# The first span of a rule-sorted token stage in tiles of 32 slots and four column groups, with the second span's sorting and groups moved later

## What was changed

Tiles of the first span have 32 slots instead of 64, and a group's 16 tiles fill four column groups of TensorE's array, 32 columns each, so that the product of a group lies in 128 partitions and 256 columns of PSUM; the second span keeps tiles of 64 slots, in two column groups, with the same shape of product. The first span has 9 groups instead of 15. Gathers are issued in fours (at the start eight, four and two) with a wait for their landing; the last six of the second span come after `bring(0, 0)`, and `bring(0, 1)` moves from among the second span's loads to the place ahead of its scatters. On VectorE, `look` for chunks 8 to 15 moves between the copies of the first span's groups, `look` for chunks 16 to 23 stands right after them, and `look` for chunks 24 to 31, `starts` and the first `slots` of the second span move to step (-2, 9); the other two `slots` are cut into pieces, one behind each score maximum. The counting matmuls move to the same step. The second span's groups stand at steps (0, 6) to (0, 10), four to a step, instead of (-1, 14) to (0, 6). The projections of sequences 2 and 3 move from (0, 14) and (1, 5) to (1, 1) and (1, 8). Lines left out rename and size buffers, and pass the span's tile size to `starts`.

```diff
@@ -53,12 +53,15 @@
-    TS = 64
-    SHIFT = 6
-    GT = 512 // TS
     FIRST = 2 * J
     SPAN = ((0, FIRST), (FIRST, NC))
-    NG = [-(-(NR + ((hi - lo) * 128 - 1) // TS) // GT) for lo, hi in SPAN]
+    TS = (32, 64)
+    SHIFT = (5, 6)
+    FIXED = (32, 76)
+    LEFT = (4, 24)
+    NG = (9, 19)
+    for (lo, hi), ts, left, ng, fixed in zip(SPAN, TS, LEFT, NG, FIXED):
+        assert left + ((hi - lo) * 128 - 1) // ts <= 4 * ng and fixed * (128 // ts - 1) + left == NR
...
-        y_out = sb("y_out", [TS, 4, GT * D])
+        y_out = sb("y_out", [128, 4, 4 * D])
...
@@ -243,15 +246,15 @@
                     + [("down", f + 1, p) for p in range(NE // 2)]
                     + [("back", f, 2), ("fold", f, 2 + J), ("back", f, 3), ("fold", f, 3 + J)])
 
-        R_AT = [(-1, 14), (-1, 15)] + [(0, g // 3) for g in range(18)]
+        R_AT = [(0, 6 + g // 4) for g in range(20)]
 
         def x_at(nb):
 
-            return {1: (0, 2), 2: (0, 13)}.get(nb, (nb - 2, XT))
+            return {1: (0, 2), 2: (1, 0), 3: (1, 6)}.get(nb, (nb - 2, XT))
 
         def proj_at(nb):
 
-            return {1: ((0, 2), (0, 2), (0, 3), (0, 3)), 2: ((0, 14), (0, 14), (0, 15), (0, 15))}.get(
+            return {1: ((0, 2), (0, 2), (0, 3), (0, 3)), 2: ((1, 1), (1, 1), (1, 2), (1, 2)), 3: ((1, 8), (1, 9), (1, 10), (1, 11))}.get(
                 nb, [(nb - 2, k) for k in PROJ])
 
         def aux_at(b, k):
@@ -275,7 +278,7 @@
                 todo.append(("rt", b - 1, 0))
             if k == GATE and 0 <= b - 2 < B:
                 todo.append(("gate", b - 2, 0))
-            if k == MT[0] and 0 <= b + 1 < B:
+            if (b, k) == (-1, 11) or k == MT[0] and 0 <= b < B - 1:
                 todo.append(("mt", b + 1, 0))
             if k in VO_STEPS and 0 <= b - 1 < B:
                 todo.append(("vo", b - 1, VO_STEPS.index(k)))
-            eng.dma_start(ys[i][g - BASE[i]], y_out[:, g % 4, :].rearrange("m (h n) -> m h n", h=2)).then_inc(y_out_sem[i][g % 4], 16)
+            eng.dma_start(ys[i][g - BASE[i]], y_out[:, g % 4, :]).then_inc(y_out_sem[i][g % 4], 16)
...
@@ -542,18 +545,27 @@
                     pool.wait_ge(S["pv_done"], 16 * (b + 1 - XAR))
                 nc.gpsimd.tensor_copy(xa[:, b % XAR, :, 1:D], xn[:, b % XNR, :, 0, 1:D]).then_inc(S["xa_ready"], 1)
 
-            fetch(range(FIRST + 10))
+            def fetch_four(c0, c1):
+
+                fetch(range(c0, c1))
+                pool.wait_ge(e_got[(c1 - 1) // QC], 16 * ((c1 - 1) % QC + 1))
+
+            fetch_four(0, FIRST)
+            fetch_four(FIRST, FIRST + 4)
+            fetch_four(FIRST + 4, FIRST + 6)
             pool.wait_ge(S["zeroed_0"], 16 * 3)
             place(0, range(FIRST))
-            for c in range(FIRST + 10, NC):
-                fetch((c,))
-                if c % 4 == 3:
-                    pool.wait_ge(e_got[c // QC], 16 * (c % QC + 1))
+            fetch_four(FIRST + 6, FIRST + 10)
+            fetch_four(FIRST + 10, FIRST + 14)
+            fetch_four(FIRST + 14, FIRST + 18)
             nc.gpsimd.memset(xa[:], 1.0).then_inc(S["xa_set"], 1)
             pool.wait_ge(S["xa_set"], 1)
             for g in range(NG[0] - 4, NG[0]):
                 store_sent(pool, g)
             bring(0, 0)
+            fetch_four(FIRST + 18, FIRST + 22)
+            fetch_four(FIRST + 22, NC)
+            bring(0, 1)
             pool.wait_ge(S["zeroed_1"], 16 * 4)
             place(1, range(FIRST, FIRST + 2 * QC))
             values(0)
@@ -564,8 +576,6 @@
                     if n >= NE_IN // 2:
                         pool.wait_ge(S["eT_ps"], PAIRS[n - NE_IN // 2][-1] + 1)
                     load_pair(pool, n)
-                if n == NP0 + 2:
-                    bring(0, 1)
                 for g in PAIRS[n - AHEAD] if n >= NP0 + AHEAD else ():
                     pool.wait_ge(S["y_ok"], g + 1)
                     store_group(pool, g)
-                            nc.scalar.copy(y_out[:, ab % 4, :], ring(a)[0:TS, :]).then_inc(S["y_ok"], 1)
+                            nc.scalar.copy(y_out[:, ab % 4, :], ring(a)[:, 0:4 * D]).then_inc(S["y_ok"], 1)
...
@@ -773,16 +783,30 @@
                 link(V.tensor_tensor(same[:, :, w - QC:w], same[:, :, w - QC:w], earlier, ALU.mult))
                 yield
                 link(V.tensor_reduce(rank[:, c0:c1], same[:, :, 0:w], AX.X, ALU.add))
-                link(V.tensor_copy(rule_i[:, c0:c1], rf))
-
-            cum, tot = bank[4][:, 0:NR], bank[5][:, 0:NR]
+                at_, a_, b_ = home[:, c0:c1], slot_i[:, 10, :], slot_i[:, 9, :]
+                if i:
+                    link(V.tensor_copy(at_, rf))
+                    link(V.tensor_scalar(b_, at_, 2, 9, ALU.logical_shift_right, ALU.logical_shift_left))
+                    link(V.tensor_scalar(a_, at_, 3, None, ALU.bitwise_and))
+                    link(V.tensor_tensor(b_, a_, b_, ALU.bitwise_or))
+                    link(V.tensor_scalar(a_, at_, float(FIXED[1]), float(-512 * NG[1] - 256), ALU.is_ge, ALU.mult))
+                    link(V.scalar_tensor_tensor(at_, a_, 256.0, b_, ALU.add, ALU.add))
+                else:
+                    link(V.tensor_scalar(at_, rf, 32.0, None, ALU.add))
+                    link(V.tensor_scalar(a_, at_, 96, 2, ALU.bitwise_and, ALU.logical_shift_left))
+                    link(V.tensor_scalar(b_, at_, 28, 7, ALU.bitwise_and, ALU.logical_shift_left))
+                    link(V.tensor_tensor(b_, a_, b_, ALU.bitwise_or))
+                    link(V.tensor_scalar(at_, at_, 3, None, ALU.bitwise_and))
+                    link(V.tensor_tensor(at_, at_, b_, ALU.bitwise_or))
+
             more, ends, first, key = (cnt[:, i, :] for i in range(4))
 
             def starts(i):
 
                 dve.wait_ge(S["ranked"], i + 1)
+                cum, tot = bank[4 - 4 * i][:, 0:NR], bank[5 - 4 * i][:, 0:NR]
                 link(V.tensor_scalar(cnt_i[:, 0, :], tot, 1.0, -1.0, ALU.max, ALU.add))
-                link(V.tensor_scalar(cnt_i[:, 1, :], cnt_i[:, 0, :], SHIFT, None, ALU.logical_shift_right))
+                link(V.tensor_scalar(cnt_i[:, 1, :], cnt_i[:, 0, :], SHIFT[i], None, ALU.logical_shift_right))
                 link(V.tensor_copy(more, cnt_i[:, 1, :]))
                 link(V.tensor_tensor_scan(ends, more, zero_nr[:], 0.0, ALU.add, ALU.add))
                 link(V.tensor_tensor(first, ends, more, ALU.subtract))
...
-                link(V.tensor_scalar(hi, tile_, 2, 8, ALU.logical_shift_right, ALU.logical_shift_left))
-                link(V.tensor_tensor(two, hi, at_in, ALU.bitwise_or))
...
+                yield
+                link(V.tensor_scalar(at_in, both, TS[i] - 1, 2, ALU.bitwise_and, ALU.logical_shift_left))
+                link(V.scalar_tensor_tensor(k, nth, float(LEFT[i] - 1), ahead, ALU.add, ALU.add))
+                link(V.tensor_scalar(dyn, k, 2, 9, ALU.logical_shift_right, ALU.logical_shift_left))
+                yield
+                link(V.tensor_scalar(low, k, 3, None, ALU.bitwise_and))
+                link(V.tensor_tensor(dyn, dyn, low, ALU.bitwise_or))
+                link(V.tensor_tensor(gap, dyn, at_, ALU.subtract))
+                yield
+                link(V.scalar_tensor_tensor(base, nth, 1.0, gap, ALU.min, ALU.mult))
+                link(V.tensor_tensor(base, base, at_, ALU.add))
+                V.tensor_tensor(pos[:, c0:c1], base, at_in, ALU.bitwise_or).then_inc(S["pos_ok"], 1)
                 dve.wait_ge(S["pos_ok"], q + 1)
 
             def tile_rules(i):
@@ -824,9 +854,8 @@
 
             run(look(0, 0))
             starts(0)
-            slots(0, 0)
+            run(slots(0, 0))
             tile_rules(0)
-            run(look(1, 1))
             dve.wait_ge(S["w_h"], 3)
             V.tensor_tensor(wqk_l[:].rearrange("p o n -> p (o n)"), wqk_f,
                             wqk_h[:].rearrange("p o n -> p (o n)").bitcast(F32), ALU.subtract).then_inc(S["w_ok"], 1)
@@ -837,17 +866,15 @@
                 V.tensor_tensor(vo_blk[r, :, hh, :], vo_blk[r, :, hh, :], vo_row0[r, :, :], ALU.subtract).then_inc(S["w_ok"], 1)
             V.tensor_scalar(gi[:], ramp_f[:, 0:NE], 1000.0, None, ALU.add).then_inc(S["w_ok"], 1)
 
-            later = chain(look(1, 2), look(1, 3))
+            later = look(1, 1)
             for g in range(NG[0]):
                 dve.wait_ge(S["y_ps"], g + 1)
                 store_sent(dve, g - 4)
-                V.tensor_copy(y_out[:, g % 4, :], bank[2 + g % 2][0:TS, :]).then_inc(S["y_ok"], 1)
-                if 5 <= g < 9 or g >= 11:
+                V.tensor_copy(y_out[:, g % 4, :], bank[2 + g % 2][:, 0:4 * D]).then_inc(S["y_ok"], 1)
+                if g >= 3:
                     next(later, None)
             run(later)
-            starts(1)
-            slots(1, 1)
-            slots(1, 2)
+            run(look(1, 2))
 
             def layernorm(b, done):
 
@@ -934,19 +961,22 @@
 
             gating = iter(())
             norms = []
-            N_AT = {1: (0, 0), 2: (0, 10), 3: (0, 14)}
```

(90 more changed lines are left out.)

## What the kernel has to compute

```python
# tokens: x (8, 512), vocabulary 8000, width 64, 100 rules
e = base_embeddings[x]
R = rule_transform[token_rules[x]]            # (8, 512, 64, 64)
h = einsum('bsd,bsde->bse', e, R)

# attention: 8 heads, rank 32
n = layernorm(h)
q, k = einsum('btd,hrd->bhtr', n, Q), einsum('bud,hrd->bhur', n, K)
p = softmax(einsum('bhtr,bhur->bhtu', q, k) / sqrt(64))
h = h + einsum('bhtd,hde->bte', einsum('bhtu,bud->bhtd', p, n), VO)

# mixture: 8 experts, hidden 128, the best two by gate
n = layernorm(h)
c = one_hot(top2(n @ Wg + bg + bias)) weighted by softmax of the two
y = einsum('teh,ehd->ted', relu(einsum('td,edh->teh', n, W1) + b1), W2) + b2
h = h + einsum('ted,te->td', y, c)
```

## The kernel as it stood

| what | value |
| --- | --- |
| time, median of 3 | 639.17 us (637.39 to 640.92) |
| the profiled execution's own time | 639.88 us |
| its span in the profile | 638.0 us |
| TensorE busy | 519.0 us, 81% |
| VectorE busy | 419.5 us, 66% |
| ScalarE busy | 287.3 us, 45% |
| GpSimd busy | 231.6 us, 36% |
| TensorE busy from 0 to 130 us | 57.8 us |
| TensorE busy from 130 to 250 us | 98.8 us |
| TensorE busy from 250 to 500 us | 244.6 us |

### Profiler output for the unedited kernel

The page is one execution under the profiler, slowest core; times in us unless marked ns, Lnnn a source line. Parts: engine busy times, 40 slices in busy tenths (PEclk is TensorE's granted clock), DMA queues, the critical chain, the costliest instruction groups (busy, mean ns, idle before and its releaser), DMA issues.

```text
span 638.0 us, 9429 instructions
## 1 busy us (share of the span) xinstructions
PE 519.0 (81%) x2732; PEld 288.2 (45%) x2732; DVE 419.5 (66%) x1018; ACT 287.3 (45%) x566; POOL 231.6 (36%) x379
## 2 busy tenths in 40 slices
PE   0178604867889896999999999999999899999683
PEld 0046501344654443545544544544454355666462
DVE  5634686734115864879868969877865775764566
ACT  0103201035555544455555554655565456376333
POOL 5766165562315200331352254133122322534422
PEclk9999955569889997999999999999999899999878
DMA  8725315533482062532330450332044000000000
GB/s 245 283 87 125 83 26 107 125 87 100 102 212 40 12 150 51 118 90 48 79 84 2 100 117 2 89 71 51 10 92 109 1 2 11 1 10 9 2 9 8
DMA packets 21936, 47.05 MB, mean 74 GB/s; under 512 B 6265, under 2 KB 11721, under 8 KB 21825
## 3 DMA queue, kind: packets, MB, share of 16 engines
q1 hardware_dynamic: 15552, 32.23, 21.2%
q0 software_dynamic: 4752, 8.20, 5.3%
q10 hardware_dynamic: 1584, 6.03, 2.9%
HBM read 9.97 MB, written 11.01 MB: 33 GB/s over the span
## 4 chain that ended last, share of the span: by engine, by line
PE 54%; DVE 14%; POOL 11%; issue 9%; DMA 7%; ACT 3%; SPq 2%; DVEq 0%; POOLq 0%; ACTq 0%
PE bank L1224 13%; PE bank L1210 9%; PE bank L1190 7%; POOL ctxT L517 5%; POOL emb_sorted L527 5%; PE bank L1152 5%; PE bank L1174 4%; PE bank L1082 4%; DVE mx L959 3%; PE bank L1146 2%; DMA ctxT<-in_table,ids 2%; PE bank L1147 2%; DVE r_sb L1006 2%; PE bank L1235 2%; DMA emb_sorted<-ctxT,pos 1%
## 5 line engine op out<-in xcount | busy, mean ns | idle before, releaser
L959 DVE TENSOR_REDUCE mx<-bank 128x1 f32<-128x512 f32 x256 | 170.3, 686 | 92.0 <-PE bank L1210 84.5
L591 POOL TENSOR_TENSOR r_sb<-r_sb 128x256 f32<-128x256 f32 x180 | 93.6, 520 | 266.7 <-DVE r_sb L1024 172.8
L650 ACT ACTIVATE prob<-bank 128x512 f32<-128x512 f32 x256 | 138.7, 596 | 58.2 <-PE bank L1190 42.6
L1210 PE MATMUL bank<-ks,qs 96*128 96x512 f32 x256 | 122.2, 485 | 13.0 <-DVE mx L959 10.0
L1224 PE MATMUL bank<-prob,xa 128*64 128x512 f32 x448 | 122.6, 626 | 0.7 <-ACT ctxT L664 0.7
L1210 PEld LDWEIGHTS bank<-ks,qs 96*128 96x128 f32 x256 | 50.6, 198 | 128.4 <-issue 107.3
L1190 PE MATMUL bank<-qs,ks 97*128 97x512 f32 x224 | 77.7, 428 | 0.0
L708 ACT ACTIVATE r_sb<-bank,stay 128x512 f32<-128x512 f32 x56 | 37.0, 686 | 44.9 <-PE bank L1147 44.7
L1082 PE MATMUL bank<-r_sb,eT 128*64 128x64 f32 (+1 forms) x544 | 43.5, 240 | 8.3 <-ACT eT L633 4.7
L1082 PEld LDWEIGHTS bank<-r_sb,eT 128*64 128x64 f32 x544 | 38.8, 152 | 16.0 <-issue 5.4
L1190 PEld LDWEIGHTS bank<-qs,ks 97*128 97x128 f32 x224 | 38.4, 194 | 15.2 <-issue 10.5
(11 more groups left out here) (159 smaller groups left out, 683.2 us busy)
## 6 DMA issues: line engine op xcount, KB each, us to landing
qs<-qk_h SPq DMA_DIRECT2D x64, 128.0 KB, 2.4
ks<-qk_h SPq DMA_DIRECT2D x56, 128.0 KB, 2.5
qs<-qk_l SPq DMA_DIRECT2D x32, 128.0 KB, 2.5
ks<-qk_l SPq DMA_DIRECT2D x28, 128.0 KB, 2.4
emb_sorted<-front ACTq DMA_DIRECT2D x4, 608.0 KB
y_sorted<-y_out POOLq DMA_DIRECT2D x19, 128.0 KB, 2.4
e_in<-emb_sorted POOLq DMA_DIRECT2D x9, 256.0 KB, 3.2
emb_sorted<-front ACTq DMA_DIRECT2D x3, 640.0 KB
```

The lines of the kernel that those rows point to most:

```text
L591: nc.gpsimd.tensor_tensor(a[:, at:at + width], src[:, 0:width], src[:, width:2 * width], ALU.add).then_inc(S["pool_chain"], 1)
L650: nc.scalar.activation(prob[:, step % NPROB, u % 2, :], bank[u % NST][:], ACT.Exp, scale=SC).then_inc(S["exp_done"], 1)
L959: V.tensor_reduce(mx[:, u // 16, u % 16:u % 16 + 1], bank[3 + n % 2][:], AX.X, ALU.max).then_inc(S["mx_done"], 1)
L1210: M(bank[3 + n % 2][:], qs[0:96, nb % 2, h, tt * 128:(tt + 1) * 128], ks[0:96, nb % 2, h, :], start=True, stop=True).then_inc(S["s_ps"], 1)
```

## Forecast, written ahead of the run

TensorE bounds the kernel from 250 us on, waits before it, so an earlier start of that stretch counts. 13 - 6 + 4 + 4 = 15 us saved gives 624 us, range 611 to 637.

## Timing with the edit

Run time went up by 1.8%.

The changed kernel took 651.69 us (median, 645.00 to 657.56) beside 638.81 us for the kernel before: a ratio of 1.0182 [1.0132, 1.0231], or 650 us: slower by 1.8% where 2.3% faster was forecast. The profiled execution has a span of 651.3 us.

A forecast was written before the change was run, and what follows sets the result against it.

The forecast's parts named there:

- The first products come 13 us earlier: Ahead of the TensorE-bound stretch: with six gathers left for later, the first bring comes at about 67 us, 13 us earlier.
- 6 us of that are lost to VectorE's work between projection and scores: One look, the starts and one slots part before scores, two more parts among the maxima, lose about 6 us.
- The load at 129.94 us leaves the path: In the first sequence, this load leaves the path, but groups come four to a step, later; no separate size given.
- The later projection of sequence 3 saves 4 us of waiting: Near the next projections' transfers, landing at 243.60 us before: projecting sequence 3 later saves about 4 us of waiting.
- Copies of half the columns save 4 us: The groups' copies go from 0.579 us towards 0.367 us; times 19 is 4 us.
- The strongest way to the other side: Second span's groups, begun at (0, 6), end after 194.68 us; sequence 2 waits at (1, 4): 644 us; slower 0.13.

## Review

### Why the prediction was wrong

The prediction was 624 us, 15 us faster: 13 us from earlier first products, less 6 us for VectorE's moved work, plus 4 us for a later projection and 4 us for shorter copies. The kernel became 12 us slower by the ratio (1.0182); the step that failed is the third below. The main cause: moving the second span's counting and its rule groups later costs 25 us, nearly twice what the new tiles gain. With the tiles alone, and the rest of the schedule put back, the kernel took 625.3 us (0.9791 of the time before).

The profiles of before and after show where it was lost (spans of 638.0 and 651.3 us; "first exponential" is ScalarE's first softmax step of a sequence). Up to the first products the change is 11.0 us shorter, from there to sequence 0's first exponential 3.9 us longer, from there to sequence 1's 5.1 us longer, from there to sequence 2's 17.4 us longer, and behind that 2.1 us shorter.

1. *The first products come 13 us earlier.* Near: the first span's products were brought back from 70.2 us on, for 81.2 before. But most of it is the tiles' doing. With the tiles alone that came at 73.7 us, although all gathers still stood ahead of it and two looks between the copies.

2. *6 us of that are lost to VectorE's work between projection and scores.* Near in size: the first exponential came at 127.5 us for 134.7, so 7.1 of 11.0 us were left. With the tiles alone it came at 125.7 us, so the rest of the change had already turned 3.5 us won at the first products into 1.9 us lost here.

3. *The load at 129.94 us leaves the path.* True of sequence 0, and the step that failed is what was made of it: no price was put on the groups' being later. Four to a step from step (0, 6) on, they sent the last store at 201.2 us instead of 194.7, although sequence 0 had begun 7 us sooner. Everything of sequence 2 hangs on that store, and its projections had been moved later too. Three waits of TensorE followed in sequence 1's steps and just ahead of them: 5.0 us, because VectorE stood at sequence 2's layer norm with sequence 1's maxima behind it; 4.9 us for sequence 2's keys; and 4.8 us for the row of maxima (the score maxima that the softmax subtracts) of sequence 1's own second half. From the first exponential of sequence 1 to that of sequence 2 it took 69.4 us, for 52.1 in the kernel before and 52.0 with the tiles alone.

4. *The later projection of sequence 3 saves 4 us of waiting.* The wait of 5.3 us that the kernel before had near there is gone, but other waits took its place, by the order of SyncE's transfers. The row of maxima of sequence 1's second half is queued behind all 24 transfers of sequence 2's queries and keys, 0.6 us each, and the first row of sequence 2 behind 12 of sequence 3's. Once the projections were later, these rows were as well: they left at 252.1 and 283.6 us, for 241.9 and 266.8 before. With the rows sent from ScalarE's queue, and nothing else altered in the changed kernel, it took 641.1 us (1.0051 of the time before), some 8 us less.

5. *Copies of half the columns save 4 us.* They did shrink, from 579 to 372 ns, 3.9 us over the 19 groups; what that is worth in the kernel's time was not measured. What was missed is larger: with two column groups the products of one group took 0.69 us for 1.15.

6. *The strongest way to the other side* had the mechanism: groups that end after 194.68 us, and sequence 2 waiting at step (1, 4). At 644 us it was sized too small, since it had one of the three waits, and not the clock. TensorE's granted clock fell from 2.4 to 1.2 GHz behind each of them: it was 0.50 from 212 to 219 us, 0.51 from 239 to 246 and 0.60 from 254 to 261, and the four matmuls of a step that take 1.01 us took 1.91.

By the traces, one of each kernel, the clock took more than the waits. From the first exponential of sequence 1 to that of sequence 2 (217 to 286 us) the granted clock was 0.79, against 0.93 in the same stage with the tiles alone. TensorE was busy 56.5 us for 45.0, with about as many instructions (191 for 183), and idle 12.5 us for 7.1: of the 17 us by which this stage is longer, 11.6 are TensorE busy longer and 5.4 are idle time. With the rows of maxima sent from ScalarE's queue the stage was 13 us shorter, though only 5.7 us of waits went, at a granted clock of 0.88.

Neither half of the move can be blamed alone. With the groups back at their old steps and only the counts later the kernel took 646.3 us (1.0125): TensorE stood 18.3 us at the first group, because the scatters waited 12.8 us for slots that VectorE now computes behind the projections. With the counts back and only the groups later it took 1.0173 of the time before, about 649.5 us, with the three waits as they were. The two costs, 21 and 24 us, add up to more than the 25 that they cost together; that late groups hide late scatters is the likely reason. Groups and projections were moved back only together; which of the two matters more was not tried. Of the 25 us, the order of the transfers explains some 8 (uncertain by about 4), the lower clock behind one wait included. The other two waits and the clock behind them, the 9 us by which sequence 0's stage is longer than with the tiles alone (one of these waits is in it), and the longer way to sequence 0 are read from the trace and were not taken away one by one.

### What to carry to other kernels

Work that is deferred to where an engine "has time" must be followed to its last consumer: here the deferred groups feed the next but one sequence, and each engine's program order, and the order of one transfer queue, turned that sequence's delay into waits of the sequence in progress. Look for small transfers that are ready early but queued behind large ones that wait for a later stage, and give them a queue of their own. A wait of TensorE is to be priced with the slower clock behind it, as these traces show it. When a change bundles a layout and a schedule, time the layout alone first.

### What the runs showed of the hardware

Products spread over several column groups of TensorE follow one another faster. A rule group of the second span before (all tiles in columns 0 to 63), the same after (two column groups), and a group of the first span after (four column groups, twice the matmuls):

```profile
143.99 1.15 PE L1082 MATMUL bank<-r_sb,eT 128*64 128x64 f32 x16 [0.30 <-ACT y_out L676]
```

```profile
163.47 0.69 PE L1115 MATMUL bank<-r_sb,eT 128*64 128x64 f32 x16 [0.71 <-ACT eT L681]
...
164.61 0.69 PE L1115 MATMUL bank<-r_sb,eT 128*64 128x64 f32 x16
```

```profile
49.00 0.65 PE L1115 MATMUL bank<-r_sb,eT 128*32 128x64 f32 x32 [0.29 <-issue]
```

That is 72 ns for a matmul, then 43, then 20, all three at the full granted clock. The Trainium skill, page "TensorEngine Tiling (Array Packing)", section "Key Properties", says that different tiles of the array can load weights and multiply in parallel; these rows agree, though they show only that the products take less time together, not that two run at once.

A small transfer can stand in its issuing engine's queue longer than it takes to move: one row of maxima stood there 5.4 us (246.67 to 252.06), of which SyncE spent about 1.1 us waiting for another transfer's landing and 4.3 us issuing six others, and it landed 1.97 us after it was issued. The Trainium skill, page "DMA: Bandwidth & Descriptors", section "Issuing engines are not separate DMA queues", says that starting transfers from several engines saves only the time to initiate them, usually small beside the transfer itself. Here the time in the queue, 5.4 us, was more than the transfer's own: with the rows started from ScalarE the row left at once, and the kernel took some 8 us less of 650.
